# Spectral nearest blocks: the product of low tokens on 64 rows, two blocks side by side on four 64x64 tiles

## What was changed

The product of low tokens on the first half of a nearest block leaves the shared loop. It runs on 64 rows against the high filter piece alone, for two ranges at a time: one on the upper rows, one on the lower rows, each on both column halves. The table gets one more load per filter. `far_mix` of the pair before moves behind the shared product, and range 0 (2) is handed over together with range 1 (3).

```diff
-TABLE_PARTS = PIECES16 + 2
+TABLE_PARTS = PIECES16 + 3
...
-                    for piece in range(PIECES16):
-                        for a in range(2):
-                            nc.tensor.matmul(out[HALF[a], :, 0:P + a], late[g % 2][:, piece, b, s, a, :],
-                                             m.hankel[:, 0, some, 1 - a:CORNER], start=opens and piece == 0, stop=piece == 1, skip_group_check=True)
+                    for a in range(2):
+                        nc.tensor.matmul(out[HALF[a], :, 0:P + a], late[g % 2][:, 0, b, s, a, :],
+                                         m.hankel[:, 0, some, 1 - a:CORNER], start=opens, stop=False, skip_group_check=True)
                     for n, (hu, hf) in enumerate(PRODUCTS):
                         for a in range(2):
-                            mm = nc.tensor.matmul(out[HALF[a], :, P + a:SPAN], ut[g % 2][:, hu, b, s, a, :],
-                                                  m.hankel[:, hf, some, CORNER:CORNER + P - a], start=False, stop=n == len(PRODUCTS) - 1, skip_group_check=True)
-                    return mm
+                            nc.tensor.matmul(out[HALF[a], :, P + a:SPAN], ut[g % 2][:, hu, b, s, a, :],
+                                             m.hankel[:, hf, some, CORNER:CORNER + P - a], start=False, stop=n == len(PRODUCTS) - 1, skip_group_check=True)
+
+                def low_corners(g, j, b, some):
+
+                    for a in range(2):
+                        for half, r in enumerate(some):
+                            mm = nc.tensor.matmul(y_ps[r][HALF[a], :, 0:P + a], late[g % 2][HALF[half], 1, b, r, a, :],
+                                                  m.hankel[HALF[half], 1 - half, 2 * j:2 * j + 2, 1 - a:CORNER], start=False, stop=True, skip_group_check=True)
+                            if a == 1:
+                                mm.then_inc(y_ok[r], 1)
...
                     for r in range(SPANS):
-                        if done and b == 0 and r == 2:
-                            far_mix(*((g, j - 1) if j else (g - 1, KP - 1)))
                         taken(y_c[r], 1)
                         if done and r == 2:
                             taken(p_c, 1)
                             product(p_ps, g, j, b, SPANS, m.hankel, 2 * SPAN, True, True).then_inc(p_ok, 1)
+                        if done and b == 0 and r == 2:
+                            far_mix(*((g, j - 1) if j else (g - 1, KP - 1)))
                         if done:
                             far_blocks(r, g, j, b)
-                        first_block(y_ps[r], g, j, b, r, r == 0).then_inc(y_ok[r], 1)
+                        first_block(y_ps[r], g, j, b, r, r == 0)
+                        if r % 2:
+                            low_corners(g, j, b, (r - 1, r))
...
     corner_low = bass.AP(phi_rows.tensor, late + PHI_ROW, [[2, C], [1, CORNER]])
     sp.dma_start(m.hankel[HALF[0], 0, k, 0:CORNER], corner_low).then_inc(m.table_in, 16)
+    sp.dma_start(m.hankel[HALF[0], 1, k, 0:CORNER], corner).then_inc(m.table_in, 16)
```

## The computation

```python
def _stu_conv(phi, u, n):
    sgn = jnp.where(jnp.arange(sl) % 2 == 0, 1.0, -1.0)
    Vf = jnp.fft.rfft(phi, n=n, axis=0)
    Uf_p = jnp.fft.rfft(u, n=n, axis=1)
    Uf_m = jnp.fft.rfft(u * sgn3, n=n, axis=1)
    U_plus = jnp.fft.irfft(Vf[None, :, :, None] * Uf_p[:, :, None, :], n=n, axis=1)[:, :sl]
    U_minus = jnp.fft.irfft(Vf[None, :, :, None] * Uf_m[:, :, None, :], n=n, axis=1)[:, :sl]
    U_minus = U_minus * sgn[None, :, None, None]
    return (U_plus, U_minus)
...
    out = jnp.einsum('btkd,k,kde->bte', U_plus, s, Mpp)
    out = out + jnp.einsum('btkd,k,kde->bte', U_minus, s, Mpm)
```

## Baseline

| what | value |
|---|---|
| median of 3 runs | 1287.92 us (1280.1 to 1290.24) |
| the profiled execution: its time, its span | 1289.29 us, 1287.5 us |
| TensorE busy, matmul / weight load | 1174.6 us (91%) / 874.6 us (68%) |
| VectorE busy | 761.8 us (59%) |
| ScalarE busy | 623.8 us (48%) |
| GpSimd busy | 241.8 us (19%) |
| mean granted TensorE clock | 0.952 |
| first and last matmul of the nearest blocks' first half (L1229) | 676.7 and 1125.3 us |

### Profiler output for the unedited kernel

One profiled execution on the slowest core, in us unless ns is written; L12 is line 12 of the kernel. 1 busy time (PEld: TensorE's weight loads), 2 busy tenths in 40 slices (PEclk: granted clock), 3 DMA queues, 4 the chain that ended last, 5 costly groups with the idle time before them and its releaser, 6 DMA issues. The chain is left out here.

```text
span 1287.5 us, 36736 instructions
## 1 busy us (share of the span) xinstructions
PE 1174.6 (91%) x15984; PEld 874.6 (68%) x15984; DVE 761.8 (59%) x1402; ACT 623.8 (48%) x1191; POOL 241.8 (19%) x232
## 2 busy tenths in 40 slices
PE   8998997998887789999879999999999999978776
PEld 5233335876776677787757778778877889866554
DVE  2993116667665566777645566565656655666652
ACT  2997763434787434444444443444344444442440
POOL 3200002740696422222221000000100000012000
PEclk9988998999998789999979999999999999999977
DMA  5900000000000233311150000000000000060002
GB/s 116 129 11 1 2 1 4 3 2 2 1 2 1 60 91 90 73 48 42 28 148 8 12 2 3 10 10 2 2 17 3 2 2 2 2 118 16 1 1 66
DMA packets 63644, 36.40 MB, mean 28 GB/s; under 512 B 31325, under 2 KB 62109, under 8 KB 63485
## 3 DMA queue, kind: packets, MB, share of 16 engines
q1 hardware_dynamic: 63101, 32.99, 12.3%
q10 hardware_dynamic: 384, 1.07, 0.4%
HBM read 22.38 MB, written 2.21 MB: 19 GB/s over the span
## 5 line engine op out<-in xcount | busy, mean ns | idle before, releaser
L1233 PE MATMUL sp_y<-hankel,sp_ut 128*64 128x256 f16 (+1 forms) x1536 | 138.0, 272 | 0.0
L1217 PE MATMUL sp_y<-hankel_sum,sp_ut 128*64 128x512 f16 x768 | 111.2, 382 | 0.0
L1217 PE MATMUL sp_y<-hankel,sp_ut 128*64 128x512 f16 x768 | 110.7, 380 | 0.0
L1229 PE MATMUL sp_y<-hankel,sp_late 128*64 128x256 f16 (+1 forms) x1024 | 110.6, 273 | 0.0
L1380 DVE TENSOR_TENSOR sp_sums_lo<-sp_y,sp_sums_hi 128x512 bf16<-128x512 f32 x128 | 85.2, 687 | 42.7 <-ACT sp_sums_hi L1344 42.3
L1233 PEld LDWEIGHTS sp_y<-hankel,sp_ut 128*64 128x64 f16 x1536 | 96.6, 109 | 0.1
L1344 ACT CAST sp_sums_hi<-sp_y 128x512 f16<-128x512 f32 x128 | 71.8, 589 | 49.0 <-PE sp_y L1233 48.1
L1353 ACT CAST sp_sums_hi<-sp_whole 128x512 f16<-128x512 f32 x64 | 42.6, 666 | 101.4 <-DVE sp_whole L1386 101.4
L1229 PEld LDWEIGHTS sp_y<-hankel,sp_late 128*64 128x64 f16 x1024 | 72.1, 109 | 26.7
L1296 PE MATMUL sp_o<-sp_sums_hi,mix 128*64 128x128 f16 (+2 forms) x1024 | 87.9, 272 | 1.0 <-DVE sp_sums_lo L1389 1.0
L1386 DVE TENSOR_TENSOR sp_whole<-sp_y,sp_shared 128x512 f32<-128x512 f32 x64 | 44.2, 691 | 70.9 <-PE sp_y L1233 70.9
(11 more groups left out here) (384 smaller groups left out, 2830.7 us busy)
## 6 DMA issues: line engine op xcount, KB each, us to landing
hankel<-phi_rows SPq DMA_DIRECT2D x32, 160.0 KB
hankel_sum<-phi_rows SPq DMA_DIRECT2D x32, 128.2 KB, 3.4
win_xt<-normed SPq DMA_DIRECT2D x64, 56.0 KB, 2.0
ex_w<-in_L_ffn_weight SPq DMA_DIRECT2D x1, 2080.0 KB
m_plus<-in_L_ffn_M_phi_plus SPq DMA_DIRECT2D x2, 1024.0 KB, 13.5
m_minus<-in_L_ffn_M_phi_minus SPq DMA_DIRECT2D x2, 1024.0 KB, 16.1
sp_late<-sp_ut SPq DMA_DIRECT2D x32, 64.0 KB, 2.1
out<-x SPq DMA_DIRECT2D x8, 256.0 KB, 3.8
```

The costliest lines, as they stand in the source:

```text
L1217: mm = nc.tensor.matmul(out[HALF[a], :, :], ut[g % 2][:, hu, b, s, a, :], table[:, hf, 2 * j:2 * j + 2, lo + 1 - a:lo + 1 - a + SPAN], sta ...
L1229: nc.tensor.matmul(out[HALF[a], :, 0:P + a], late[g % 2][:, piece, b, s, a, :], m.hankel[:, 0, some, 1 - a:CORNER], start=opens and piece ...
L1233: mm = nc.tensor.matmul(out[HALF[a], :, P + a:SPAN], ut[g % 2][:, hu, b, s, a, :], m.hankel[:, hf, some, CORNER:CORNER + P - a], start=Fal ...
```

## Forecast, written ahead of the run

The prediction took TensorE to bound the spectral stage and summed 1287.9 - 13.7 (streaming) + 0.7 (hand-over) + 28 (shape changes) = 1303 us, or 1298 with 0.09 us a change. It forecast 1302 us, range 1275 to 1316.

## On the chip

New time over old: 1.019, so slower.

The changed kernel took 1309.1 us (median of 4 runs, 1308.15 to 1309.47), the kernel before on the same chip 1284.4 us (4 runs, 1280.1 to 1290.24). The ratio is 1.019, with a 95% interval of 1.016 to 1.023: the change makes the kernel 24.7 us slower.

The account below looks back on a forecast made before the run.

Parts of the forecast that it names:

- TensorE sets the pace of the spectral stage: Spectral stage: TensorE busy 100.00 of 100.00 us, VectorE 58.24, ScalarE 44.15, so every TensorE microsecond moves the end.
- the low product halves its streaming: Spectral stage: product of low tokens on four 64x64 tiles takes 0.21 us a pass, not 0.43; 13.7 us less over 64.
- The term for changes of shape: Spectral stage: 128 short 64-row blocks make 256 changes of tile shape, adding 28 us at 0.11 us each, 23 at 0.09.
- the later hand-over: Ranges 0 and 2 handed over up to 1.7 us later; other engines have slack, only 0.7 us added at the very end.
- the 16 added table loads cost nothing: Table loads of 16 KB each, issued long before the spectral stage, were to add nothing.
- The strongest way to the other side: Rival: window stage gaps come from its waits, changing shape is free, time 1275 us; no chance of its own given.

## Looking back

### Why the prediction was right, and where it was wrong

The prediction said 1302 us with a range of 1275 to 1316, and slower by over 1% as the likeliest outcome. The kernel took 1309.1 us, 1.9% slower than before. The direction and the main cause were right. The number is nearer than the change: the prediction started from 1287.9 us, the median of three runs, where four gave 1284.4. It forecast 14 us more and the kernel took 24.7 us more, so the high starting point hid 3.5 us of the miss.

The main cause: changing the shape of TensorE's tiles costs more than the narrower tiles save. It is 16.4 us of the loss; 16 added table loads (about 7 us) and the new order of the work (2 to 3 us) are the rest. Every one of the 128 blocks of 64x64 matmuls stands between 128x64 matmuls, and loses 0.11 us going in and 0.13 us coming out, because no weights of the next shape are loaded while the old matmuls stream. With the same product on 128 rows in the same places, the spectral stage fell from 472.0 to 455.6 us and the kernel from 1309.1 to 1296.0 us.

The Trainium skill, "TensorEngine Tiling (Array Packing)", section Key Properties, says that changing the tiling mode, not just the tile, drains TensorE. The trace agrees: the first load of each new shape starts with its matmul, and the same load within one shape runs 0.05 to 0.2 us ahead.

Step by step:

- That TensorE sets the pace of the spectral stage was right. It is busy 99.5 to 100 of 100 us in every kernel, and when the gaps were taken out of the stage (16.4 us) the kernel fell by 13.1 us.
- That the low product halves its streaming, 13.7 us saved, was right. With the four 64x64 matmuls of each block issued twice, the same streaming once more, the stage grew by 13.3 us.
- The term for changes of shape was right in kind and a little small. It was taken from the window attention of the kernel before, which mixes tile shapes, at 0.09 to 0.11 us a change, 23 to 28 us. Measured, it is 0.235 us a block, 128 x 0.235 = 30 us: 16.4 us of the stage by which it exceeds the kernel with 128 rows, and the 13.7 us saved on top. It's the leaving that was undersized, 0.13 us and not 0.09.
- That the later hand-over costs 0.7 us at the very end came true there: the last mixing waits 1.6 us instead of 1.0. That it costs nothing before that was wrong. With only the order of the change left, the spectral stage was 456.1 us against 453.4. Of these 2.7 us 1.4 are a new wait at the autoregressive part, which was overlooked, 0.2 one for a PSUM buffer, and 1.1 stay open.
- That the 16 added table loads cost nothing was wrong, and it is the largest step that failed. It looked at their bytes, 16 KB each, and not at the queue that issues them. SyncE's queue is full in the first 16 chunks of the window attention, an issue takes 0.6 us, and the attention runs behind it. TensorE waited 4.4 us there for the attention's own loads, which it had not done before. Moving the added loads to the later chunks saved 5.0 us with the 64x64 tiles and 8.1 us with 128 rows.
- The strongest way to the other side, free changes of shape and 1275 us, fell with the gaps.

The parts add up about: 1284.4 + 30.1 (gaps) - 13.7 (streaming) + 2.2 (order, 455.6 less 453.4) + 6.9 (window attention) = 1309.9 us, measured 1309.1. That it fits to 0.8 us is luck. The gaps, the streaming and the order together are the 18.6 us by which the stage grew, the window attention is one more difference of two single executions, and two others are left out: 0.7 us ahead of the attention, and 7.4 us less behind the stage, where the profiled kernel before ran at a lower clock (0.79 against 0.91 over the last 452 matmuls).

What stays open: the later loads didn't restore the window attention fully in the kernel with 64x64 tiles (220.3 against 216.9 us, one execution each). Its granted clock from 500 to 560 us was 0.91 where the kernel before had 1.00, and 0.89 with the early loads. With 128 rows and later loads it was 0.91 too, and the attention took only 215.8 us, so the clock of this window alone doesn't settle it. Whether the clock follows the waits for data or chance wasn't separated.

### What to carry to other kernels

Narrower tiles that run side by side pay only if enough of them follow one another. Here one entry and exit of the shape costs 0.24 us, and four matmuls of 256 columns on 64x64 tiles save 0.107 us, 0.027 us each. By these numbers a block would need about nine such matmuls to break even; that is an estimate, no run here had such a block. Read the price of a change of shape from any place of the trace where two shapes meet, by starts and not by busy time. And count DMAs added to a queue by their issues: ask first whether anything waits behind that queue there.

### What the runs showed of the hardware

- Four 64x64 tiles run fully side by side in float16: four more matmuls of 256 columns took 0.104 us (by the stage) to 0.11 us (by the starts) at a granted clock of 1.00. A single tile of 128x64 takes as long for one of them: two abreast start one every 0.053 us.
- A TensorE that changes shape 256 times still reads as 99.6% busy: the modelled ends cover the gaps. The distances between starts tell (0.24 us for four matmuls that stream 0.107 us), and, more roughly, the count of matmuls in 100 us (1284 against 1365).
- A DMA of 16 KB took SyncE's queue 0.60 us to issue, one of 160 KB 0.53 us, and most of the attention's own 0.59 us.
- The granted clock over the same work differed between two executions: 0.79 over the last 452 matmuls of the profiled kernel before, 0.91 in the changed one. They took 74.6 and 66.2 us, a difference of 8.4 us, a third of the effect looked for.
